# The Fourier stage's first image comes from a contiguous copy made during attention

## The diff under test

Attention gets four more transfers on SyncE, after the stores of the four tiles of the turns `UNITS` and `UNITS + 1` (tiles 112 to 115). Each copies 64 rows of image 0, channels 32 to 63, from the input in device memory to a new tensor `first` in device memory that holds nothing else. SyncE waits for the four at the end of the stage. The Fourier stage loads image 0 from `first`, with two transfers as before, one for each half; images 1 to 7 are loaded as before.

```diff
@@ local_mixer
+        gathered = p.sem("gathered")
...
                     store(m, k)
+                    if isinstance(m, int) and m in (UNITS, UNITS + 1):
+                        r = ((m - UNITS) * 2 + k) * (H // 4)
+                        sp.dma_start(first[r:r + H // 4], x[0, r:r + H // 4, :, HALF:C]).then_inc(gathered, 16)
...
                         sp.wait_ge(stored[k][s].sem, stored[k][s].done(NT // 2 - 1))
+                sp.wait_ge(gathered, 16 * 4)
@@ global_mixer
-                load(0, 0)
+                for hh in range(2):
+                    sp.dma_start(xs[:, 0, hh], first[hh * P:(hh + 1) * P]).then_inc(x_loaded.sem, 16)
@@ build
+    first = nc.dram_tensor("first", [H, W, HALF], F32).ap()
```

More of the change, by code:

```diff
@@ L555, in local_mixer @@
 def local_mixer(nc, x, cat, ident_d, wq_d, wk_d, wv_d, bq_d, bk_d, pos_d, mask_d, onehot_d, avg_d, fresh_d, pick_d,
-                mean0, rstd0):
+                first, mean0, rstd0):
     B = x.shape[0]
@@ L1210, with global_mixer @@
 TWO_PI = 6.2831850
-def global_mixer(nc, x, cat, dft, params, mean0, rstd0):
+def global_mixer(nc, x, first, cat, dft, params, mean0, rstd0):
     B = x.shape[0]
@@ L1698, in build @@
         local_mixer(nc, x, cat, a["ident"], a["wq"], a["wk"], a["wv"], a["bq"], a["bk"], a["pos"], a["mask"],
-                    a["onehot"], a["avg8"], a["fresh"], a["pick"], mean0, rstd0)
-        global_mixer(nc, x, cat, dft, params, mean0, rstd0)
+                    a["onehot"], a["avg8"], a["fresh"], a["pick"], first, mean0, rstd0)
+        global_mixer(nc, x, first, cat, dft, params, mean0, rstd0)
         project(nc, x, cat, y, a["ident"], a["proj_w"], a["proj_b"], a["bv"], a["avg1"], mean1, rstd1)
```

## The program it belongs to

```python
x = x + L0(group_norm(x))        # x: (8, 256, 256, 64) float32
...
def L0(x):
    x1 = local_mixer(x[..., :32])     # attention in 8 x 8 windows
    x2 = global_mixer(x[..., 32:])    # per channel and image:
    #   F = rfft2(plane); amplitude and phase get weight and bias;
    #   plane = abs(irfft2(...))
    return concatenate([x1, x2], -1) @ proj_w.T + proj_b
x = x + conv_scan(group_norm(x))
```

## The kernel as it stood

| | |
|---|---|
| time, median of 3 runs | 9495.68 us |
| lowest run | 9491.4 us |
| profiled execution's own time | 9495.36 us |
| span of that execution in the profile | 9493.5 us |
| TensorE (PE) busy | 8909.9 us, 94% |
| VectorE (DVE) busy | 7698.6 us, 81% |
| ScalarE (ACT) busy | 6223.9 us, 66% |
| GpSimd (POOL) busy | 2514.2 us, 26% |
| bytes moved by the transfers | 1084.02 MB |
| first and last fold in the Fourier stage, start | 4730.7 and 6680.2 us |

### One profiled run, no edit

How to read it: one execution, slowest core, us unless ns; L and a number is a source line. 1 busy time by engine, 2 the same in 40 slices (tenths; PEclk the granted TensorE clock), 3 DMA queues, 4 the chain that set the end, 5 groups by cost and what they waited for, 6 DMA issues and landing times. The chain is left out here.

```text
span 9493.5 us, 234690 instructions
## 1 busy us (share of the span) xinstructions
PE 8909.9 (94%) x78204; PEld 6496.9 (68%) x78204; DVE 7698.6 (81%) x13629; ACT 6223.9 (66%) x10423; POOL 2514.2 (26%) x2188
## 2 busy tenths in 40 slices
PE   5999999999999999999688888888599998999999
PEld 4878878878878877788577777777455554555554
DVE  6888888888888888888588888888477777777777
ACT  4777777777777777777477777777466664333333
POOL 2554554555455455444100000000022220000000
PEclk9999999999999999999899999999799999999999
DMA  7556556556555565522626666662499995444444
GB/s 145 57 55 65 57 57 64 57 58 62 57 61 60 56 63 60 54 33 30 64 27 71 71 71 71 71 71 35 115 380 379 379 379 200 177 173 171 174 170 168
DMA packets 3314736, 1084.02 MB, mean 114 GB/s; under 512 B 3066537, under 2 KB 3207596, under 8 KB 3273388
## 3 DMA queue, kind: packets, MB, share of 16 engines
q1 hardware_dynamic: 3181484, 948.05, 54.1%
q10 hardware_dynamic: 133120, 134.23, 4.3%
HBM read 679.42 MB, written 402.65 MB: 114 GB/s over the span
## 5 line engine op out<-in xcount | busy, mean ns | idle before, releaser
L925 PE MATMUL attn_scores<-attn_kb,attn_qb 128*128 128x256 f32 x8192 | 2046.5, 393 | 15.1 <-DMA attn_kb<-in_pos 6.7
L765 POOL TENSOR_TENSOR attn_kb<-attn_kst,attn_mask 64x2048 f32<-64x2048 f32 x512 | 1841.1, 3596 | 562.1 <-ACT attn_kst L1021 537.5
L925 PEld LDWEIGHTS attn_scores<-attn_kb,attn_qb 128*128 128x128 f32 x8192 | 1475.6, 190 | 286.1 <-issue 17.9
L467 PE MATMUL scan_conv<-scan_u,scan_cw 128*128 128x512 f32 x3072 | 1405.6, 593 | 14.1 <-DVE scan_u L421 14.1
L1116 DVE TENSOR_TENSOR attn_ss<-attn_scores,attn_mx 128x1024 f32<-128x1024 f32 x1024 | 1253.4, 1224 | 65.6
L1113 DVE TENSOR_REDUCE attn_mx<-attn_scores 128x16 f32<-128x1024 f32 x1024 | 1242.0, 1213 | 15.1 <-PE attn_scores L925 14.7
L1038 ACT ACTIVATE attn_ss<-attn_ss 128x1024 f32<-128x1024 f32 x1024 | 1087.7, 1062 | 197.5 <-DVE attn_ss L1116 183.6
L936 PE MATMUL attn_turned<-attn_ident,attn_ss 128*128 128x128 f32 x8192 | 1063.9, 273 | 0.2 <-DVE attn_pts L1123 0.2
L192 POOL COPY proj_src<-proj_raw 128x2048 f32<-128x2048 f32 x128 | 243.8, 1904 | 3035.6 <-DMA proj_raw<-in_x 2248.6
L501 ACT ACTIVATE scan_g<-scan_conv,scan_cb 128x512 f32<-128x512 f32 x512 | 351.7, 687 | 965.9 <-PE scan_conv L467 965.9
L936 PEld LDWEIGHTS attn_turned<-attn_ident,attn_ss 128*128 128x128 f32 x8192 | 927.2, 141 | 0.8 <-DVE attn_pts L1123 0.4
(11 more groups left out here) (197 smaller groups left out, 16557.2 us busy)
## 6 DMA issues: line engine op xcount, KB each, us to landing
proj_raw<-cat SPq DMA_DIRECT2D x128, 1024.0 KB, 6.4
proj_raw<-in_x SPq DMA_DIRECT2D x128, 1024.0 KB, 8.5
y<-proj_ys ACTq DMA_DIRECT2D x128, 1024.0 KB, 6.8
scan_y<-y SPq DMA_DIRECT2D x64, 2048.0 KB, 7.7
out<-scan_out SPq DMA_DIRECT2D x256, 512.0 KB, 4.8
attn_ahead<-in_x SPq DMA_DIRECT2D x56, 2048.0 KB, 16.7
attn_xt<-in_x SPq DMA_DIRECT2D x256, 256.0 KB, 4.5
cat<-attn_lo SPq DMA_DIRECT2D x4096, 16.0 KB
```

The costliest lines, as they stand in the source:

```text
L467: last = nc.tensor.matmul(pc[c][:], cw[:, d, :], u[c][:, :, d:d + H2], start=(d == 0), stop=(d == 2))
L765: last = nc.gpsimd.tensor_tensor(kb[k][s][r, 8 * half:8 * half + 8], kst[half][r].unsqueeze(2).to_broadcast([64, 8, HEADS, 64]), mask[r].u ...
L925: last = nc.tensor.matmul(ps[c % 2][:, w], qb[k][s][:, q], kb[k][s][:, q].rearrange("p h t -> p (h t)"), start=True, stop=True)
```

## Forecast, written ahead of the run

The prediction took the load of image 0, awaited by VectorE at the Fourier stage's start, to set the end: 9495.7 - 38 (faster load) + 2 (copies), about 9460 us, range 9443 to 9484.

## On the chip

Change in run time: -0.41%.

The changed kernel takes 9455.14 us (median of 6 runs, 9451.46 to 9457.51) and the kernel before, in the same session, 9493.61 us. The ratio is 0.9959, with a 95% interval of 0.9946 to 0.9973: 38.5 us, or 0.4%, faster. (One of the six runs of the kernel before was disturbed and took 14029.17 us; it is not in the ratio, and without it that kernel's median is 9492.94 us and the difference 37.8 us.) The profiled execution of the changed kernel took 9454.0 us, and its span is 9451.2 us against 9493.5 us before.

A forecast was written before the change was run, and what follows sets the result against it.

The forecast's parts named there:

- The bound: Fourier stage's start: VectorE's only idle time on an image transfer, 52.1 us for image 0, sets the end; later work shifts forward.
- The size of the gain: Load of image 0: 8.39 MB at 419 GB/s instead of 145 GB/s, 20 us instead of 58, saves about 38 us.
- The price of the copies: Late attention: four 2.1 MB copies, about 15 us each or more, mostly hidden beside TensorE's work; 2 us charged.
- The other side: Late attention: copies hold SyncE's queue up to 29.1 us, four stalls of about 13 us, ending near 9510 us; no separate chance.
- The later image loads: Fourier stage: image loads after image 0 run beside work and released nothing; image 1's starts earlier, but nobody waits for it.

## Looking back

### Why the prediction was right

The cause of the measured 38.5 us is the size of the pieces in one load, that of the Fourier stage's first image, which is the only image load that anyone waits for. In 65536 pieces of 128 bytes it takes 59.8 us from its issue to the first fold, in 256 contiguous pieces of 32 KB it takes 21.9 us. With this load alone made contiguous, and no copies, the kernel took 9453.33 us; with the whole change 9455.14 us; with the copies alone 9491.12 us against 9490.79 us of the kernel before.

- The bound: the prediction read VectorE's single wait of 52.1 us for the image, with the compute engines at zero, as time on the path that sets the end. It was: the wait fell to 14.3 us, and the 37.9 us gained between the load's issue and the first fold are still there at the stage's last fold, the projection and the end.
- The size of the gain: 8.39 MB at the contiguous rate of the statistics stage (419 GB/s) instead of 145 GB/s gave 58 - 20 = 38 us. Measured: 37.8 us off the wait, with the new load at 390 to 419 GB/s. A rate read elsewhere in the same trace, for contiguous rows too, carried over.
- The price of the copies: four copies in late attention, of about 15 us each or more, were to be mostly hidden, and 2 us were charged for them. Each took 15.3 to 15.5 us from issue to landing. Measured with the copies alone: 0.3 us between the medians, with an interval of 9 us either way, and TensorE busy for 30 of 30 us beside them.
- The other side: the fear was that each copy would hold SyncE's queue and delay attention's loads and stores. Half of it came true. The two transfers of a tile's load behind a copy are held for 12 to 17 us instead of 1.8 us. But that load belongs to a tile about three tiles of 35 us ahead, and the stores behind it catch up within the tile, so the delay reaches no engine. GpSimd, which takes the tiles in, waited 95.4 us for tile loads over all of attention, against 95.3 us before.
- The later image loads: image 1 is still loaded at 146 GB/s and starts 40 us sooner, and nobody waits for it, as predicted.
- What is left of the difference: the forecast of 9460 us lies 4.9 us above the measured 9455.14. Some 2 us of it are the charge for the copies, which no run shows, and another 2 are the starting point: 9495.68 us was the median of three runs, and over six the kernel before had 9493.61 us. All of this is small against runs of one kernel that differ by 4 to 9 us, so that the forecast came so near is in part luck.

What the prediction did not settle, and what its sum would have come out right without: why the small pieces are slow. Skipping half of the input is not it: pieces of 1024 bytes out of every 2048 took 26.7 us from issue to fold. Reading from the input is not it either: the new tensor, read without gaps but landed in pieces of 128 bytes, took 59.9 us. What the three sizes fit is a fixed cost for each piece, an estimate of 8 to 9 ns on each of 16 engines, on top of its bytes at the contiguous rate; what that fixed cost is made of, no run shows.

### What to carry to other kernels

Here the stage's first load, for which every engine waits, was worth all the time taken off it, while the loads of the same form in the middle of the stage cost nothing; look for the one wait by name and count before costing a layout. Small pieces can be gathered into a contiguous tensor earlier, beside work that is bound by another engine, if the queue's order leaves the loads and stores behind the copy more slack than the copy takes. For the price of a load, count its pieces on both sides, and take the rate from a transfer of the same form in the same trace. Check the size that an edit gives the pieces: here the one meant to load 512 bytes at a time loaded 1024, and the page's count of packets showed it.

### What the runs showed of the hardware that was not expected

- Small pieces where the data lands cost as much as small pieces where it is read: 59.9 us from issue to fold for contiguous reads that landed in 128-byte pieces in SBUF, 59.8 us for reads of 128-byte pieces that landed contiguously. The trace records the two loads differently: the first in 4096 packets of 2 KB, the second in 65536 of 128 bytes. It is not that packets never show the destination: the stage's stores, contiguous in SBUF and in 128-byte pieces in device memory, are recorded in packets of 128 bytes (65536 for the last image), and run at 145 GB/s too (5060 to 5100 us of the kernel before).
- For 8.39 MB issued by SyncE into SBUF: 145 GB/s in pieces of 128 bytes, 348 to 353 GB/s in pieces of 1024 bytes, 419 GB/s in pieces of 32 KB. A fixed 9.2 ns for each piece and engine, worked out from the first and the last, gives an estimate of 339 GB/s for the second.
- Where in a row a 128-byte piece begins made no difference. The loads ahead for the statistics alternate, every four of them, between channels 0 to 31 (the start of a position's 256 bytes) and channels 32 to 63; 20 of them in the kernel before all landed within 16.5 to 16.8 us (tile's view of that load, 300 to 1770 us):

```profile
L720 SPq DMA_DIRECT2D attn_ahead<-in_x x20: 440/440/454, 361.5 to 1706.9; - x20
...
DMA to landing us min/median/max: 16.5/16.8/16.8
```
